# First destination partition of a token bank: even and odd four-partition groups by turns

## What was changed

Only the function home is changed.

```diff
 def home(r, m):
 
-    return QT * r + m
+    return 4 * (m // 2) + 2 * r + m % 2
```

## The computation

```python
h = jnp.take(weight.T, x, axis=0)                      # 64 x 128 x 64
h = h + attn(layernorm(h), Wq, Wk, Wv, Wo)             # sigmoid(q k * 8), relu(wv @ Wo)
h = h + ffn(layernorm(h), router_w1, ..., expert_b3)   # softmax router, top 2 of 6 experts
```

## Baseline

| | us |
|---|---|
| median of three runs | 265.5 (265.18 to 265.72) |
| profiled execution, whole | 267.37 |
| its span, first to last instruction | 265.2 |
| G stage, first POOL issue to the last table row | 27.6 to 120.0 |

### Its profile

One profiled execution on the slowest core, in us unless ns is written; L12 is line 12 of the kernel. 1 busy time (PEld: TensorE's weight loads), 2 busy tenths in 40 slices (PEclk: granted clock), 3 DMA queues, 4 the chain that ended last, 5 costly groups with the idle time before them and its releaser, 6 DMA issues.

```text
span 265.2 us, 5873 instructions
## 1 busy us (share of the span) xinstructions
PE 213.3 (80%) x2356; PEld 90.5 (34%) x2356; DVE 162.2 (61%) x363; ACT 104.7 (39%) x188; POOL 80.7 (30%) x122
## 2 busy tenths in 40 slices
PE   0677875899699879985465797999899997989883
PEld 0454432234333434335344341343324232322211
DVE  4232851226975866794556669697888877564251
ACT  1239331033533444240233342736354545454340
POOL 4000663333353344005662325170805050101010
PEclk9999997569979979996575579999999999999999
DMA  7650699999999899630000959085765849395811
GB/s 140 132 158 5 150 202 226 217 209 218 222 218 218 190 226 216 138 79 4 0 0 11 223 130 211 25 200 137 180 156 115 182 104 193 88 205 127 173 42 40
DMA packets 25770, 37.85 MB, mean 143 GB/s; under 512 B 15376, under 2 KB 16592, under 8 KB 25744
## 3 DMA queue, kind: packets, MB, share of 16 engines
q1 hardware_dynamic: 18864, 19.92, 33.6%
q0 software_dynamic: 5216, 16.98, 29.8%
q10 hardware_dynamic: 1664, 0.58, 1.1%
HBM read 17.79 MB, written 2.83 MB: 78 GB/s over the span
## 4 chain that ended last, share of the span: by engine, by line
PE 46%; DVE 18%; DMA 15%; ACT 6%; POOL 5%; issue 5%; SPq 3%; ACTq 1%; DVEq 0%
PE PS L668 10%; PE PS L644 9%; PE PS L807 6%; DMA G<-Gs 6%; DMA xb<-ids_scratch 5%; PE PS L778 4%; PE PS L794 4%; POOL st L388 4%; ACT H L482 3%; DMA wo_s<-wo 2%; SPq L335 2%; DVE Htab L928 2%; DVE lead L1068 2%; PE PS L680 2%; DVE rem L960 2%
## 5 line engine op out<-in xcount | busy, mean ns | idle before, releaser
L228 POOL DMA_DIRECT2D G<-Gs x64 | 33.5, 529 | 67.5 <-ACT Gs L467 58.4
L644 PE MATMUL PS<-A,BD 32*32 32x256 f32 x1024 | 37.6, 434 | 12.2 <-ACT Gs L467 6.5
L1047 DVE SCALAR_TENSOR_TENSOR H2g<-PS,nb_s,WB 128x1024 f32<-128x1024 f32 x24 | 30.7, 1279 | 11.0 <-PE PS L794 10.8
L482 ACT ACTIVATE H<-PS,b_s 128x512 f32<-128x512 f32 x48 | 30.2, 680 | 17.5 <-PE PS L778 17.4
L977 DVE COPY Gs<-PS 128x512 f32<-128x512 f32 x32 | 20.9, 685 | 26.2 <-PE PS L644 15.0
L668 PE MATMUL PS<-G,cnt 128*64 128x512 f32 x128 | 33.8, 661 | 0.0
L467 ACT ACTIVATE Gs<-PS 128x512 f32<-128x512 f32 x32 | 17.6, 595 | 35.4 <-PE PS L644 31.8
L794 PE MATMUL PS<-H,W2s 64*64 64x512 f32 x192 | 26.1, 615 | 5.6 <-ACT H L482 5.6
L778 PE MATMUL PS<-X,W1s 64*128 64x512 f32 x96 | 29.0, 682 | 0.7 <-ACT H L482 0.7
L644 PEld LDWEIGHTS PS<-A,BD 32*32 32x32 f32 x1024 | 16.8, 110 | 29.3 <-issue 12.1
L807 PE MATMUL PS<-H2g,W3s 128*64 128x512 f32 x96 | 25.5, 615 | 0.4 <-DVE H2g L1047 0.4
(11 more groups left out here) (112 smaller groups left out, 311.2 us busy)
## 6 DMA issues: line engine op xcount, KB each, us to landing
G<-Gs POOLq DMA_DIRECT2D x64, 256.0 KB, 8.6
WB<-gate_scratch SPq DMA_DIRECT2D x16, 768.0 KB, 7.8
xb<-ids_scratch SPq DMA_DIRECT2D x8, 256.0 KB, 7.4
h_out<-Y SPq DMA_DIRECT2D x8, 256.0 KB, 6.9
GG<-gate_scratch SPq DMA_DIRECT2D x64, 12.0 KB
vo_scratch<-VOs SPq DMA_DIRECT2D x2, 256.0 KB, 2.1
VOr<-vo_scratch SPq DMA_DIRECT2D x4, 128.0 KB, 3.0
wk_s<-wk SPq DMA_DIRECT2D x2, 128.0 KB, 5.2
```

What stands on the lines that cost most here:

```text
L228: eng.dma_start(G2[half % G2_RING][first::8, :, :], Gs[n % GS_RING][:, m, :]).then_inc(sent[n % GS_RING][m], 16)
L482: ins = act.activation(H1[q][:, u * HT:(u + 1) * HT], PS[:, B_L1 + u, :], ACT.Relu, bias=b1_s[:, u, q:q + 1])
L644: ins = pe.matmul(PS[32 * x:32 * x + 32, B_G + i, w * NV:(w + 1) * NV], BD[n % BD_RING][rows, x].rearrange("p c f -> p (c f)")[:, w::2], A ...
L1047: dve.scalar_tensor_tensor(out=H2g[q][:], in0=two_banks(l2_bank(q)), scalar=nb2_s[:, q:q + 1], in1=WB[s % RING][:, q, :], op0=ALU.max, op1 ...
```

## A guess before measuring

G transfers keep the DMA engines full, and the ring of three units waits for them before 60 us. Rate 1.8 plus clock 0.8 makes 2.6 us, taking the 265.5 us median to 262.9; range 260.9 to 265.6.

## Timing with the edit

Faster: a run takes 1.2% less time than it did.

With the change the kernel takes 263.3 us (median of 20 runs, 261.36 to 265.86), beside 266.8 us for the kernel before on the same chip. The ratio is 0.9883, 95% interval 0.9849 to 0.9918: about 3.1 us faster.

The account below looks back on a forecast made before the run.

Parts of the forecast that it names:

- Step (1): Whole kernel: no instruction added, removed or moved, all waits stay, transfers keep size and source; cost nothing.
- Step (2): G transfers before 50 us: neighbours differing in parity raise the rate from 214 to 244 GB/s; number 11 lands 1.8 us earlier.
- Step (3): Behind number 11: DVE's copy, unit 6 and first contraction use the gain directly; after 60 us DMA stays ahead.
- Step (4): First contraction, from 53 us: half-clock work falls from 4.0 to 2.4 us, saving 0.8 us.
- the windows near 240: Sign, G stage: 0.7 us windows no longer alternate between 198 and 250 GB/s but lie near 240 throughout.
- Unit 6 "before 49.5 us": Sign, PE in the G stage: unit 6 starts before 49.5 us; it ran from 50.74 us in the old profile.
- The table's end "2 to 3 us earlier": Sign, end of the G stage at 120 us: comes 2 to 3 us earlier, with the distance to the end unchanged.
- The waits "to some 10 us": Sign, DVE and ACT: their waits for G transfers fall from 14.8 us to some 10.
- the gain ends at the clock: Rival, first contraction: full clock returns at 57.0 us all the same, half the gain is lost, 264.6 us; chance 0.10.
- transfers run one after the other: Rival, G queue: engines in step write each transfer alone, rate stays 214 GB/s, 265.5 us; no effect, chance 0.13.
- A small overlap only: Rival, G queue: transfers mix for a short part of their time, rate rises 6%, 0.8 us gained, 264.7 us; chance 0.10.
- The slower rival: Rival, before 50 us: engines two transfers apart always share a parity, 1.2 us later, 266.7 us; chance 0.10.

Follow-up runs that it names:

- f1: The changed kernel measured once more with nothing altered: 263.3 us, ratio 0.9886 to the kernel before.
- e6: Changed kernel, with the sending order in units 8 to 15 altered to restore runs of four transfers of one parity: 263.44 us, ratio 0.987 to the kernel before.
- e2: Kernel before, with destination groups set so that parity stays the same for eight transfers instead of four: 268.45 us, ratio 1.0078.
- e1: Changed kernel with a different home, so parity changes after every second transfer instead of every one: 264.05 us, ratio 0.9862 to the kernel before.
- e3: Kernel before, with the two 256 KB loads of ids held back until unit 11 is on PE: 267.13 us, ratio 0.9955.
- e8: Kernel before, with the two loads of ids moved early, ahead of the counts in SP's queue: 265.47 us, ratio 0.9946.

## Afterwards

### Why the prediction was right, step by step

The forecast was 262.9 us, a gain of 2.6 us from 265.5 us. Measured are 263.3 us, a gain of 3.1 us by the ratio (2.2 to 4.0 us) and of 3.5 us by the medians. The time lies nearer to the forecast than the gain does, because the kernel before, measured beside it, took 266.8 us.

**Step (1), nothing moved:** the chain has the same pieces in the same order, and the durations of what is not waiting agree (POOL 1.55, DVE 0.70, unit 6 2.33 us).

**Step (2), the rate, 1.8 us:** that the order of parities sets the rate is shown by the run lengths, 81.6 to 64 us. That the reason is engines writing both parities at the same time stays an inference, since no trace names the groups being written. The terms were off in two ways that nearly cancel. The transfers gained more than I took, 16.5% against 12.3% of the engines' time. The slowest engine, for which number 11 waits, got less of it in after: twelve transfers at 1.235 - 1.031 us would be 2.4 us, and number 11 came 1.48 us earlier, with the engines' landings 4.7 us apart (4.0 before). In f1 it came 2.20 us earlier, with landings 3.9 us apart. The mean of the two, 1.84 us, is the forecast, but a single profile would have given either.

**Step (3), who uses it:** DVE's copy, unit 6 and the contraction follow number 11 without a gap, and the second half of the contraction joins the first. After 60 us the cover stays; e6 shows it by itself.

**Step (4), the clock, 0.8 us:** from number 11 to unit 7 another 0.78 us is gained, in after as in f1. At half clock were 2.7 us of the contraction (52.31 to 55.0 us) and 2.6 us in f1, where I took 2.4, after 4.0 before. That the 2.4 came so close is luck: it was a mean of three stretches, with no row for this one. That the earlier return is the change's doing is not shown. In e2, whose transfers are slower than before, the clock is back 26.9 us after the first issue (29.5 before, 26.7 in after, 26.0 in f1), and from number 11 to unit 7 it takes 8.6 us (9.3 before, 8.5 in after and f1). So the one trace of before may have had a long stretch by chance.

**What the sum did not have:** 0.3 us more between unit 7 and the end of the table, in both executions. The half clock now ends at 75.5 and 95.9 us in the next two groups, 1.3 and 0.5 us after their contractions start, where it was 2.2 and 1.0 us. That would suffice; it was not tried alone. From the end of the table to the end of the span, after is 0.45 us shorter than before and f1 0.05 us longer: no effect of the change.

**What I said would show it:** the windows near 240 do. Unit 6 "before 49.5 us" does not hold in after (49.98), because that stage began 0.71 us later; from the first issue on it is 21.70 instead of 23.17 us. A time in the trace should be given from the start of its stage. The table's end "2 to 3 us earlier" came 2.56 us earlier in after and 3.30 us in f1. The waits "to some 10 us" came out as 16.4 and 10.1: that sign was badly chosen, the chain is the one to read.

**The rivals.** That the gain ends at the clock did not come about: the clock returned earlier in both executions. That transfers run one after the other, or that the groups don't matter, is refuted by the run lengths. A small overlap only is refuted by its size: 212 to 254 GB/s are 20%, and from runs of eight (206) 23%, not 6%. The Trainium skill (SBUF — State Buffer, section "Can I just issue two DMAs to hit both halves?") says that two concurrent DMAs, one at partition 0 and one at partition 64, serialize, with 6% between one and two. No run here has two transfers alone, and each transfer here reaches both of those halves. For transfers queued behind each other on engines that have drifted apart, the traces show the 20%. The slower rival, with engines two transfers apart, is seen in none of the six profiles with alternating parity: their transfers took 64.1 to 67.6 us in all. In e6, which alternates up to unit 7, the engines' landings of number 11 lie 6.1 us apart, some six transfers, and the rate there is 255 GB/s all the same.

### What to carry to other kernels

When many strided transfers stand in one queue and the rate swings with a fixed period, look at which destination each of them has: here the same bytes took 16.5% less of the engines' time by letting neighbours go to different four-partition groups, at no instruction. Price such a gain by the transfer that the chain waits for and its slowest engine, and go by two executions of either kernel at least, since that landing differed by 0.7 us between two of the same kernel. Where transfers are hidden, the rate pays nothing (e6), and an engine that arrives earlier can stand at the next thing that is late: here a 3.29 us stop of PE, and loads moved onto the last transfers.

### What the runs showed of the hardware that I had not expected

- The rate of a queue of 256 KB copies from SBUF to SBUF depends on how many neighbours write groups of one parity, over a wide span: 206, 212, 229 and 254 GB/s for eight, four, two and one, from the queue's time in e2, before, e1 and after.
- The 16 engines of one queue do not keep step. Number 11 landed on the last of them 4.0 us (before), 4.7 us (after), 6.1 us (e6) and, with the ids moved away, 1.4 us (e3) after the first, and the last one sets when the semaphore is full.
- PE stopped for up to 3.29 us (e3, e8) in the middle of a unit without a wait that the profile shows, beside a late 16 KB packet on the instructions' queue while the G transfers kept the DMA engines full.
